# Window attention on one core: the exponential moved ahead of a copy, and another copy moved from ScalarE to VectorE

## The chip, the cores and the metric

The kernel runs on 1 core of one Trainium2 chip. The metric is the device time of one execution in microseconds (us). Engines are written as the profile writes them where rows are quoted: PE is TensorE (PEld its weight loads), DVE is VectorE, ACT is ScalarE, POOL is GpSimd, SP is SyncE.

## The reference

The reference is a chain of four layers on an image batch of 16 x 128 x 56 x 56 in float32. The change lies in the first one. Cut to what matters:

```python
x = x + dwconv3x3(x, pos_w, pos_b)
y = layernorm(x)
q, kv = split(y @ qkv_w + qkv_b)                 # 49 windows of 8 x 8 pixels, 128 channels
idx = top_k(mean(q) @ mean(k).T, 4)              # four windows of keys and values for each window
k_sel, v_sel = gather(kv, idx)                   # 4 x 64 pixels, 4 heads of 32 channels
att = softmax(q_pix * SCALE @ k_sel)             # 64 x 256 for each of 4 heads
o = att @ v_sel
o = (o + dwconv5x5(v)) @ wo_w + wo_b             # "lepe" is the 5 x 5 convolution
x = x + o
x = x + gelu(layernorm(x) @ mlp_w1 + b1) @ mlp_w2 + b2
```

Layers 2 to 4 (deformable convolution with a group norm, a Fourier mixer, quantised convolutions) are not touched.

## The kernel before

Everything is written by hand in per-engine programs with semaphores; each engine runs its own list of instructions strictly in order, so the order in the code is the order on the chip. The function `attention_phase` treats 16 images one after the other. An image has a stage of 49 windows (7 rows of 7, `row` and `v` in the code, n the running number), and after it a tail (output projection, second norm, MLP). The rows 1 to 4 of an image run in a hardware loop of two rows, the others are written out.

One window n passes through the engines like this:

1. GpSimd copies four windows of keys and values into `kvsel` (L996). `kvsel` has two buffers; the copies for n wait until the values of n-2 have been turned (`vt`).
2. TensorE, `scores` (L1075): the scores into one PSUM tensor, `p_scores`. It waits for `sel` (gather) and for `exp` of n-1, since that reads the same PSUM.
3. VectorE, `score_max` (L1315): the negated maximum of each row.
4. ScalarE, `exponent` (L1499): two exponentials from PSUM into `prob`, with the sums in `tot`.
5. VectorE, `invert` (L1321): reciprocal of the sums. ScalarE, `normalise` (L1507): scales `prob`.
6. TensorE, `turn_probs` (L1091): transposes the probabilities into PSUM bank 5; ScalarE, `copy_probs` (L1518): copies them out into `probT`.
7. TensorE, `turn_values` (L1082): transposes the values into PSUM bank 4; `turned_values` (L1513) copies them out into `vT`, 128 x 256.
8. TensorE, `weigh_values` (L1103), two windows later; VectorE, `outputs` (L1331), adds the result to the image.

TensorE's order in window n is: scores of n, weigh_values of n-2, turn_values of n, turn_probs of n-1, then side work: a round of the 5 x 5 convolution (`lepe`, L1115) in windows v = 2 to 6, ten matmul passes of the next image's 3 x 3 convolution (`conv`, L1024) in v = 0 and 1, and a mean (L1033) and a variance (L1038) in v = 3 and 6. VectorE has as side work one tap of the 5 x 5 convolution (`tap`, L1343) in five of seven windows, ahead of `invert`, and behind it taps of the 3 x 3 convolution (`position`, L1262, two each in v = 0 and 1) and parts of the next image's norm. ScalarE has some for the norm (L1460, L1465, L1472, L1454) and a copy of queries (L1493), behind `normalise`.

Of the kernel before, what the change touches and what calls it, by code (L numbers as in the profile page):

```python
# [11 lines left out]
ACT = mybir.ActivationFunctionType  # L12
AX = mybir.AxisListType

C = 128
# [12 lines left out]
def at(i):  # L28

    return START + i  # L30
# [780 lines left out]
def attention_phase(nc, B, x_d, w, out_img):  # L811
    with ExitStack() as ctx:
# [22 lines left out]
        x1 = sb("x1", [C, HW])  # L835
        z = sb("z", [C, HW])
        dev = sb("dev", [C, 2, CPX])
        std = sb("std", [C, 2, CPX])
        y = sb("y", [C, NW, WPX])
        kv = sb("kv", [C, NW, 2, WPX])  # L840
        vpad = sb("vpad", [C, H + 4, W + 4])
        oimg = sb("oimg", [C, HW])
        sq = sb("sq", [C, 2, CPX])

        ysum = sb("ysum", [C, NW])
# [3 lines left out]
        top = sb("top", [NW, 8])  # L849
# [4 lines left out]
        qrow = sb("qrow", [C, 2, NWIN, WPX])  # L854
# [4 lines left out]
        vT = sb("vT", [C, 2, 2, C])  # L859
# [5 lines left out]
        bank = [p_scores[:, k] for k in range(2)] + [ps(f"bank{k}", [C, 512]) for k in range(2, 8)]  # L865
# [4 lines left out]
        S = {n: sem(n) for n in names}  # L870
# [4 lines left out]
        def buf(odd, v):  # L875
            return (odd + v) % 2
# [10 lines left out]
        def share(total, v):  # L887
            return total * v // NWIN
# [350 lines left out]

        @block.vector  # L1240
        def _(dve):
            for n in ("posed tapped x1 dev rn vpad ysum qkmc lcopy top topidx nb rec oc x2 dev2 rn2 z fin".split()):
                dve.sem_inc(S[n], START)
            dve.wait_ge(S["const"], 160)
            for k in range(9):
# [7 lines left out]
            def position(b, c, k):  # L1253

                if k == 0:
                    dve.wait_ge(S["load"], 16 * b + 16)
                    dve.wait_ge(S["moved"], at(NCK * b + c - NCK + 1))
                else:
                    dve.wait_ge(S["posed"], at(DVE_TAPS3 * (NCK * b + c) + k))
                dve.sem_inc(S["issue"], 1)  # L1260
                start = padded[:, bass.ds(c * WIN + 1, WIN), 1:W + 1] if k == 0 else rows(x1n, c)
                dve.scalar_tensor_tensor(out=rows(x1n, c), in0=padded[:, bass.ds(c * WIN + k // 3, WIN), k % 3:k % 3 + W],  # L1262
                                         scalar=taps3[:, k:k + 1], in1=start, op0=ALU.mult, op1=ALU.add).then_inc(S["posed"], 1)
# [48 lines left out]
            def score_max(n, i):  # L1312
                dve.wait_ge(S["s"], at(n + 1))
                dve.wait_ge(S["exp"], at(n - 1))
                dve.tensor_reduce(nmax[:, i, :], p_scores[:, :, 0:TOPK * WPX], AX.X, ALU.max,  # L1315
                                  negate=True).then_inc(S["nb"], 1)

            def invert(n, i):
                dve.wait_ge(S["exp"], at(n + 1))
                dve.wait_ge(S["pn"], at(n - 1))  # L1320
                dve.reciprocal(inv[:, i, :], tot[:, i, :]).then_inc(S["rec"], 1)  # L1321

            def sums(r):
                return oimg[:, bass.ds(r * CPX, CPX)].rearrange("c (r w) -> c r w", w=W)

            def outputs(n, r, v, tapped):

                dve.wait_ge(S["pv"], at(n + 1))
                dve.wait_ge(S["tapped"], at(tapped))
                here = sums(r)[:, :, WIN * v:WIN * (v + 1)]  # L1330
                dve.scalar_tensor_tensor(out=here, in0=bank[6][:, 0:WPX].rearrange("c (r q) -> c r q", q=WIN), scalar=V["lepe_b"],  # L1331
                                         in1=here, op0=ALU.add, op1=ALU.add).then_inc(S["oc"], 1)

            def tap(b, r, k, v):

                if k == 0:
                    dve.wait_ge(S["lepe"], at(NCK * b + r + 1))
                else:
                    dve.wait_ge(S["tapped"], at(DVE_TAPS * (NCK * b + r) + k))
                    dve.wait_ge(S["oc"], at(NW * b + NWIN * r + v - 1))  # L1340
                dve.sem_inc(S["issue"], 1)
                start = bank[7][:, 0:CPX].rearrange("c (r w) -> c r w", w=W) if k == 0 else sums(r)
                dve.scalar_tensor_tensor(out=sums(r), in0=vpad[:, bass.ds(r * WIN + k, WIN), 4:4 + W],  # L1343
                                         scalar=taps5[:, 5 * k + 4:5 * k + 5], in1=start, op0=ALU.mult, op1=ALU.add).then_inc(S["tapped"], 1)
# [25 lines left out]
            def windows(b, more):  # L1370
                def row(r, odd, first, last):
                    for v in range(NWIN):
                        n = b * NW + r * NWIN + v
                        score_max(n, buf(odd, v))
                        done, end = share(DVE_TAPS, v), share(DVE_TAPS, v + 1)
                        if v >= 2:
                            outputs(n - 2, r, v - 2, DVE_TAPS * (NCK * b + r) + done)
                        elif not first:
                            outputs(n - 2, r - 1, v - 2 + NWIN, DVE_TAPS * (NCK * b + r))
                        for k in range(done, end):  # L1380
                            tap(b, r, k, v)
                        invert(n, buf(odd, v))
                        if more:
                            if v == 0:
                                position(b + 1, r, 0)
                                position(b + 1, r, 1)
                            if v == 1:
                                position(b + 1, r, 2)
                                position(b + 1, r, 3)
                            if v == 2:  # L1390
                                residual(b + 1, r)
                            if v == 3 and not first:
                                norm(b + 1, r - 1, 1 - odd)
                            if v == 4:
                                deviation(b + 1, r, odd)
                            if v == 6 and not first:
                                window_sums(b + 1, r - 1)

                each_row(dve, row)
                for v in (NWIN - 2, NWIN - 1):  # L1400
                    outputs(NW * b + NW - NWIN + v, NWIN - 1, v, DVE_TAPS * NCK * (b + 1))
# [39 lines left out]

        @block.scalar
        def _(act):
            for n in ("sq std log log2 kcopy vcopy qc qrow vtc exp pn ptc y sq2 std2 gelu".split()):
                act.sem_inc(S[n], START)
            act.wait_ge(S["zero"], 2)
            act.wait_ge(S["qb"], 1)
# [47 lines left out]
            def exponent(n, i):  # L1495
                act.wait_ge(S["nb"], at(n + 1))
                act.wait_ge(S["pt"], at(n - 1))
                for g in range(2):
                    last = act.activation(prob[:, i, g, :], p_scores[:, g, 0:TOPK * WPX], ACT.Exp,  # L1499
                                          bias=nmax[:, i, g:g + 1], accum_out=tot[:, i, g:g + 1])  # L1500
                last.then_inc(S["exp"], 1)
# [5 lines left out]
                    last = act.activation(prob[:, i, g, :], prob[:, i, g, :], ACT.Copy, scale=inv[:, i, g:g + 1])  # L1507
                last.then_inc(S["pn"], 1)

            def turned_values(n, i):  # L1510
                act.wait_ge(S["vt"], at(n + 1))
                act.wait_ge(S["pv"], at(n - 1))
                act.activation(vT[:, i].rearrange("c g p -> c (g p)"), bank[4][:, 0:2 * C], ACT.Copy).then_inc(S["vtc"], 1)  # L1513

            def copy_probs(n, i):
                act.wait_ge(S["pt"], at(n + 1))
                act.wait_ge(S["pv"], at(n - 1))
# [24 lines left out]
            def windows(b, more):  # L1542
                queries_of_row(b, 0, 0)

                def row(r, odd, first, last):
                    for v in range(NWIN):
                        n = b * NW + r * NWIN + v
                        if not first or v >= 1:
                            copy_probs(n - 1, buf(odd, v + 1))
                        exponent(n, buf(odd, v))  # L1550
                        turned_values(n, buf(odd, v))
                        normalise(n, buf(odd, v))
                        if v == 3 and not last:
                            queries_of_row(b, r + 1, 1 - odd)
                        if more:
                            if v == 1 and not first:
                                log_var(b + 1, r - 1, 1 - odd)
                                deviate(b + 1, r - 1, 1 - odd)
                            if v == 4 and not first:
                                affine(b + 1, r - 1, 1 - odd)  # L1560
                            if v == 5:
                                square(b + 1, r, odd)

                each_row(act, row)
                copy_probs(NW * b + NW - 1, 0)
# [537 lines left out]
```

## Time and profile before

| what | us |
|---|---|
| median of 3 runs | 10336.27 (10332.29 to 10344.95) |
| the profiled execution, its own time | 10334.87 |
| its span | 10333.2 |
| PE busy, share of the span | 7735.3 (75%) |
| DVE busy | 6222.1 (60%) |
| ACT busy | 4817.1 (47%) |
| POOL busy | 4694.5 (45%) |

The spans' shares are averages over four layers with different limits. The attention phase is the first part, up to about 4610 us (its last VectorE work, L1367, starts at 4608.3). In a timeline row the first number is the start in us from the span's start, the second the length of the group; "[0.76 <-issue]" at a row's end is the idle time of the engine before it and what ended it. A group "x8" is eight instructions merged.

### The profile page before, as it was taken

The numbers are of one execution on the slowest core, as the hardware profiler recorded it, in microseconds if no ns is written. First come the engines' busy times: TensorE is split into PE (matmuls) and PEld (weight loads), VectorE is DVE, ScalarE is ACT, GpSimd is POOL, SyncE is SP. The second block draws the span as 40 slices with busy tenths as digits, with TensorE's granted clock in tenths as the row PEclk, the third lists the DMA queues.
The fourth block names the chain that finished last, engine by engine and source line by source line (L and its number), as shares of the span: only waits on it lengthen the run. The fifth ranks groups of instructions, "written<-read, shape, count | busy, mean of one in ns | idle before, by whom it ended". The sixth has DMA issues, their size and how long they took to land. (4 is left out here: it accounts for less than half of the span.)

```text
span 10333.2 us, 197974 instructions
## 1 busy us (share of the span) xinstructions
PE 7735.3 (75%) x53024; PEld 4636.1 (45%) x53024; DVE 6222.1 (60%) x14558; ACT 4817.1 (47%) x11167; POOL 4694.5 (45%) x6816
## 2 busy tenths in 40 slices
PE   6888888888888888865576777777777777766783
PEld 2444443444444444433455555555555555554331
DVE  3444455444444444435677777777777777774664
ACT  3666676666666666652233223332232233322445
POOL 1222222222222222225777777777777777772000
PEclk8999999999999999986788888888788888877886
DMA  2222122222222222216777777777777777773105
GB/s 60 56 56 56 51 55 56 54 62 55 61 61 56 61 56 56 49 42 189 232 244 239 243 239 240 242 232 242 239 241 236 241 241 242 239 216 110 68 0 199
DMA packets 440836, 1450.62 MB, mean 140 GB/s; under 512 B 76840, under 2 KB 78376, under 8 KB 423336
## 3 DMA queue, kind: packets, MB, share of 16 engines
q0 software_dynamic: 284672, 950.76, 31.5%
q1 hardware_dynamic: 152600, 461.58, 15.1%
q10 hardware_dynamic: 2448, 25.69, 0.7%
q8 instruction: 420, 6.88, 0.3%
q14 instruction: 696, 5.70, 0.2%
HBM read 1222.11 MB, written 215.61 MB: 139 GB/s over the span
## 5 line engine op out<-in xcount | busy, mean ns | idle before, releaser
L286 POOL DMA_INDIRECT sa_got<-scratch_table,sa_idx x3456 | 3489.7, 1010 | 1156.6 <-issue 988.4
L361 DVE SCALAR_TENSOR_TENSOR sa_got<-sa_got,sa_frac 128x256 f32<-128x256 f32 x3456 | 1468.9, 480 | 848.5 <-DMA sa_got<-scratch_table,sa_idx 741.7
L996 POOL COPY at_kvsel<-at_kv 128x128 f32 x3136 | 1042.5, 333 | 1966.1 <-issue 1362.7
L533 PE MATMUL sa_p_turn<-sa_ident,sa_smp 128*128 128x128 f32 x3536 | 725.6, 323 | 1082.9 <-DVE sa_smp L367 1078.9
L689 ACT ACTIVATE sa_samp<-sa_p_turn 128x384 f32<-128x384 f32 (+1 forms) x1200 | 580.1, 487 | 2001.2 <-PE sa_p_turn L533 1999.0
L533 PEld LDWEIGHTS sa_p_turn<-sa_ident,sa_smp 128*128 128x128 f32 x3536 | 478.0, 165 | 1306.1 <-issue 1288.5
L367 DVE SCALAR_TENSOR_TENSOR sa_smp<-sa_got,sa_frac 128x128 f32<-128x128 f32 x3456 | 1013.7, 349 | 40.9
L541 PE MATMUL sa_p_conv<-sa_samp,sa_wdcn 128*128 128x256 f32 x3744 | 968.2, 410 | 9.5 <-ACT sa_img L697 9.5
L1075 PE MATMUL at_scores<-at_kvsel,at_qrow 32*64 32x256 f32 x6272 | 539.6, 407 | 549.5 <-issue 371.4
L1499 ACT ACTIVATE at_prob<-at_scores,at_nmax 128x256 f32<-128x256 f32 x1568 | 724.7, 471 | 261.5 <-DVE at_nmax L1315 261.5
L541 PEld LDWEIGHTS sa_p_conv<-sa_samp,sa_wdcn 128*128 128x128 f32 x3744 | 752.1, 216 | 118.3 <-ACT sa_img L697 13.8
L1315 DVE TENSOR_REDUCE at_nmax<-at_scores 128x2 f32<-128x512 f32 x784 | 539.9, 689 | 350.0 <-PE at_scores L1075 342.2
L1507 ACT ACTIVATE at_prob<-at_prob,at_inv 128x256 f32<-128x256 f32 x1568 | 712.8, 502 | 44.4 <-issue 10.2
L1518 ACT ACTIVATE at_probT<-at_bank 128x512 f32<-128x512 f32 x784 | 467.0, 596 | 515.8 <-PE at_bank L1091 506.7
L1007 POOL COPY at_x<-at_x1n 128x448 f32<-128x448 f32 x105 | 59.0, 562 | 1378.7 <-DVE at_z L1367 1378.7
L1075 PEld LDWEIGHTS at_scores<-at_kvsel,at_qrow 32*64 32x64 f32 x6272 | 184.0, 132 | 1081.9 <-issue 1081.7
L1321 DVE RECIPROCAL at_inv<-at_tot 128x2 f32<-128x2 f32 x784 | 130.2, 166 | 818.6 <-ACT at_prob L1499 817.6
L1115 PE MATMUL at_bank<-at_v,at_packed 128*32 128x448 f32 x4480 | 527.6, 553 | 17.2 <-DMA at_v<-scratch_values 17.2
L1091 PE MATMUL at_bank<-at_ident,at_prob 128*128 128x128 f32 x3136 | 481.2, 277 | 21.8 <-ACT at_prob L1507 21.3
L1024 PE MATMUL at_bank<-at_padded,at_diag 128*128 (+1 forms) x1120 | 482.3, 564 | 13.6 <-DMA at_padded<-in_x_pad 13.6
L1810 PE MATMUL qu_bank<-qu_padded,qu_diag_w 128*128 128x448 bf16 x2016 | 400.8, 360 | 73.3 <-DVE qu_padded L1867 43.1
L677 ACT ACTIVATE sa_trow<-sa_p_misc 128x512 f32<-128x512 f32 x416 | 248.9, 598 | 378.8 <-PE sa_p_misc L523 351.0
(224 smaller groups left out, 14107.4 us busy)
## 6 DMA issues: line engine op xcount, KB each, us to landing
at_v<-scratch_values SPq DMA_DIRECT2D x448, 358.0 KB
scratch_table<-sa_trow SPq DMA_DIRECT2D x416, 256.0 KB
sa_got<-scratch_table,sa_idx POOLq DMA_INDIRECT x3456
scratch_values<-at_vpad SPq DMA_DIRECT2D x16, 1800.0 KB
at_padded<-in_x_pad SPq DMA_DIRECT2D x16, 1682.0 KB, 7.1
scratch_after<-at_z SPq DMA_DIRECT2D x16, 1568.0 KB, 6.4
sa_shared<-scratch_after SPq DMA_DIRECT2D x16, 1568.0 KB, 10.1
sa_xin<-scratch_after SPq DMA_DIRECT2D x64, 392.0 KB, 6.0
```

What stands on the lines that cost most here:

```text
L286: pool.indirect_dma_start(out=got[rows, slot, k, :], out_offset=None, in_=tables[j][:, :], in_offset=bass.IndirectOffsetOnAxis(ap=cells[ro ...
L361: last = dve.scalar_tensor_tensor(out=got[rows, slot, k, 0:2 * C], in0=got[rows, slot, k, 2 * C:4 * C], scalar=parts(tap)[:, 0:1], in1=got ...
L367: last = dve.scalar_tensor_tensor(out=smp[rows, g, k, :], in0=got[rows, slot, k, C:2 * C], scalar=parts(tap)[:, 1:2], in1=got[rows, slot, ...
L533: last = pe.transpose(p_turn[(j + t + g) % 2][:, k * TP:k * TP + m], smp[0:m, g, k, :], ident[0:m, 0:m])
L541: last = pe.matmul(p_conv[:, 0:width], wdcn[:, k, :], samp[:, (j + c) % 2, k, 0:width], start=(k == 0), stop=(k == 8))
L689: act.activation(to, src, ACT.Copy).then_inc(S["copied"], 1)
L996: copy = pool.tensor_copy(kvsel[:, buf(odd, v), :, k, :], kv[:, bass.ds(src, 1), :, :].rearrange("c o t p -> c (o t) p"))
L1075: last = pe.matmul(p_scores[h % 2 * WPX:(h % 2 + 1) * WPX, h // 2, 0:TOPK * WPX], qrow[p, odd, v, :], kvsel[p, i, 0, :, :].rearrange("c k ...
L1115: last = pe.matmul(bank[7][32 * g:32 * g + 32, 0:CPX], packed[:, g, k, :], v4[:, odd, g, :].rearrange("c (h w) -> c h w", w=WP)[:, k:k + W ...
L1315: dve.tensor_reduce(nmax[:, i, :], p_scores[:, :, 0:TOPK * WPX], AX.X, ALU.max, negate=True).then_inc(S["nb"], 1)
L1499: last = act.activation(prob[:, i, g, :], p_scores[:, g, 0:TOPK * WPX], ACT.Exp, bias=nmax[:, i, g:g + 1], accum_out=tot[:, i, g:g + 1])
L1507: last = act.activation(prob[:, i, g, :], prob[:, i, g, :], ACT.Copy, scale=inv[:, i, g:g + 1])
```

## The change

ScalarE issues the exponentials of window n before it copies the turned probabilities of n-1, instead of after. The copy of the turned values (`turned_values`, 128 x 256 float32 from PSUM bank 4) moves from ScalarE to VectorE, where it stands behind `outputs` and ahead of `tap` and `invert`. Its waits stay: for `vt` of n and for `pv` of n-2.

```diff
@@ block.vector
+            def turned_values(n, i):
+                dve.wait_ge(S["vt"], at(n + 1))
+                dve.wait_ge(S["pv"], at(n - 1))
+                dve.tensor_copy(vT[:, i].rearrange("c g p -> c (g p)"), bank[4][:, 0:2 * C]).then_inc(S["vtc"], 1)
...
                             outputs(n - 2, r - 1, v - 2 + NWIN, DVE_TAPS * (NCK * b + r))
+                        turned_values(n, buf(odd, v))
                         for k in range(done, end):
                             tap(b, r, k, v)
                         invert(n, buf(odd, v))
@@ block.scalar
-            def turned_values(n, i):
-                act.wait_ge(S["vt"], at(n + 1))
-                act.wait_ge(S["pv"], at(n - 1))
-                act.activation(vT[:, i].rearrange("c g p -> c (g p)"), bank[4][:, 0:2 * C], ACT.Copy).then_inc(S["vtc"], 1)
...
+                        exponent(n, buf(odd, v))
                         if not first or v >= 1:
                             copy_probs(n - 1, buf(odd, v + 1))
-                        exponent(n, buf(odd, v))
-                        turned_values(n, buf(odd, v))
                         normalise(n, buf(odd, v))
```

On ScalarE, in the windows of a loop row, before (L1518 copies turned probabilities, L1499 is the exponential, L1513 copies turned values, L1507 scales):

```order
L1518 ACTIVATE at_probT<-at_bank 128x512
L1496 REGISTER_ALU
L1499 ACTIVATE at_prob,at_tot<-at_scores,at_nmax 128x256 x2
L1513 ACTIVATE at_vT<-at_bank 128x256
L1507 ACTIVATE at_prob<-at_prob,at_inv 128x256 x2
```

The same window after the change, where the lines are L1505 (exponential), L1519 (copy of probabilities) and L1513 (scaling):

```order
L1502 REGISTER_ALU
L1505 ACTIVATE at_prob,at_tot<-at_scores,at_nmax 128x256 x2
L1519 ACTIVATE at_probT<-at_bank 128x512
L1513 ACTIVATE at_prob<-at_prob,at_inv 128x256 x2
```

The exponential now stands first, and the copy of probabilities stands where the copy of values stood, between the exponential and the scaling.

On VectorE, window v = 4 of a loop row, before (L1315 maximum, L1331 outputs, L1343 tap, L1321 reciprocal, L1276 side work):

```order
L1315 TENSOR_REDUCE at_nmax<-at_scores 128x2
L1331 SCALAR_TENSOR_TENSOR at_oimg<-at_bank,at_vec,at_oimg 128x8x8
L1343 SCALAR_TENSOR_TENSOR at_oimg<-at_vpad,at_taps,at_oimg 128x448
L1321 RECIPROCAL at_inv<-at_tot 128x2
L1274 REGISTER_ALU
L1276 TENSOR_TENSOR at_dev<-at_x1n,at_bank 128x448
```

And after, with the same instructions on shifted lines:

```order
L1315 TENSOR_REDUCE at_nmax<-at_scores 128x2
L1336 SCALAR_TENSOR_TENSOR at_oimg<-at_bank,at_vec,at_oimg 128x8x8
L1326 COPY at_vT<-at_bank 128x256
L1348 SCALAR_TENSOR_TENSOR at_oimg<-at_vpad,at_taps,at_oimg 128x448
L1321 RECIPROCAL at_inv<-at_tot 128x2
L1274 REGISTER_ALU
L1276 TENSOR_TENSOR at_dev<-at_x1n,at_bank 128x448
```

One copy has been put between `outputs` and the tap, ahead of the reciprocal. TensorE's and GpSimd's lists stay as they were.

## Rows read from the trace of the kernel before

**Rows 1.** One image's windows: busy time of PE, PEld, DVE, ACT, POOL; clock, DMA.
```profile
1015.00:1194.00 179.00, 154.66 (x1756) 76.14 (x1754) 105.91 (x230) 144.09 (x413) 63.94 (x190) 0.98 0.24 55
```

**Rows 2.** Waits in 1015:1194: who, for whom, us in total, times, longest.
```profile
DVE at_inv L1321 <- ACT at_prob L1499: 49.5, 47, 2.6
...
ACT at_probT L1518 <- PE at_bank L1091: 30.0, 35, 2.7
PE at_scores L1075 <- issue: 21.8, 22, 2.0
```

**Rows 3.** Timeline, ScalarE, from one exponential to the next: start us, length us.
```profile
1114.01 0.47 ACT L1499 ACTIVATE at_prob<-at_scores,at_nmax 128x256 f32<-128x256 f32 x1
...
1114.91 0.39 ACT L1513 ACTIVATE at_vT<-at_bank 128x256 f32<-128x256 f32 x1
1115.35 0.91 ACT L1507 ACTIVATE at_prob<-at_prob,at_inv 128x256 f32<-128x256 f32 x2
...
1117.01 0.60 ACT L1518 ACTIVATE at_probT<-at_bank 128x512 f32<-128x512 f32 x1 [0.29 <-PE at_bank L1091]
1117.50 0.47 ACT L1499 ACTIVATE at_prob<-at_scores,at_nmax 128x256 f32<-128x256 f32 x1
```

**Rows 4.** Timeline, VectorE, in the same window.
```profile
1115.06 0.17 DVE L1321 RECIPROCAL at_inv<-at_tot 128x2 f32<-128x2 f32 x1 [0.86 <-ACT at_prob L1499]
1115.85 0.69 DVE L1315 TENSOR_REDUCE at_nmax<-at_scores 128x2 f32<-128x512 f32 x1 [0.62 <-PE at_scores L1075]
```

**Rows 5.** Timeline, TensorE, seven windows in a row.
```profile
1097.19 0.66 PE L1075 MATMUL at_scores<-at_kvsel,at_qrow 32*64 32x256 f32 x8
...
1108.14 0.66 PE L1075 MATMUL at_scores<-at_kvsel,at_qrow 32*64 32x256 f32 x8
...
1111.63 0.66 PE L1075 MATMUL at_scores<-at_kvsel,at_qrow 32*64 32x256 f32 x8 [0.76 <-issue]
...
1115.13 0.66 PE L1075 MATMUL at_scores<-at_kvsel,at_qrow 32*64 32x256 f32 x8 [0.76 <-issue]
...
1116.37 0.60 PE L1091 MATMUL at_bank<-at_ident,at_prob 128*128 128x128 f32 x4
1116.90 0.96 PE L1115 MATMUL at_bank<-at_v,at_packed 128*32 128x448 f32 x8
1117.79 1.02 PE L1038 MATMUL at_bank<-at_sq,at_mean_of 128*128 128x448 f32 x2
1118.74 0.66 PE L1075 MATMUL at_scores<-at_kvsel,at_qrow 32*64 32x256 f32 x8
...
1120.43 2.42 PE L1024 MATMUL at_bank<-at_padded,at_diag 128*128 x6
1122.78 0.66 PE L1075 MATMUL at_scores<-at_kvsel,at_qrow 32*64 32x256 f32 x8
...
1124.46 1.67 PE L1024 MATMUL at_bank<-at_padded,at_diag 128*128 x4
```

**Rows 6.** Timeline, GpSimd: first gather copy of three windows that run unhindered.
```profile
1090.23 0.30 POOL L996 COPY at_kvsel<-at_kv 128x128 f32 x1 [4.61 <-issue]
...
1093.41 0.30 POOL L996 COPY at_kvsel<-at_kv 128x128 f32 x1 [0.62 <-issue]
...
1096.57 0.30 POOL L996 COPY at_kvsel<-at_kv 128x128 f32 x1 [0.62 <-issue]
```

**Rows 7.** Groups by form: VectorE copies out of PSUM, a later stage; mean ns after the bar.
```profile
L410 DVE COPY sa_half<-sa_p_prod 128x448 f32<-128x448 f32 x112 | 69.2, 619 | 33.1 <-PE sa_p_prod L577 33.0
...
L410 DVE COPY sa_freq<-sa_p_prod 128x112 f32<-128x112 f32 x16 | 4.4, 272 | 0.0
```

**Rows 8.** Timeline, VectorE, second window of a row: reciprocal to next maximum.
```profile
1100.62 0.17 DVE L1321 RECIPROCAL at_inv<-at_tot 128x2 f32<-128x2 f32 x1 [0.40 <-ACT at_prob L1499]
...
1101.86 0.69 DVE L1262 SCALAR_TENSOR_TENSOR at_x1n<-at_padded,at_taps,at_x1n  x1 [0.24 <-DVE at_x1n L1262]
1102.46 0.68 DVE L1315 TENSOR_REDUCE at_nmax<-at_scores 128x2 f32<-128x512 f32 x1
```

More of the change, by code:

```diff
@@ L1241, in _ @@
         def _(dve):
-            for n in ("posed tapped x1 dev rn vpad ysum qkmc lcopy top topidx nb rec oc x2 dev2 rn2 z fin".split()):
+            for n in ("posed tapped x1 dev rn vpad ysum qkmc lcopy top topidx nb rec vtc oc x2 dev2 rn2 z fin".split()):
                 dve.sem_inc(S[n], START)
@@ L1443, in _ @@
         def _(act):
-            for n in ("sq std log log2 kcopy vcopy qc qrow vtc exp pn ptc y sq2 std2 gelu".split()):
+            for n in ("sq std log log2 kcopy vcopy qc qrow exp pn ptc y sq2 std2 gelu".split()):
                 act.sem_inc(S[n], START)
```

## Prediction

> **What bounds the kernel now.** I read the stretch of one image's windows first, then who waits there, then one window on each engine. In these 179 us ScalarE is busy 144 us, TensorE 155, VectorE 106 and GpSimd 64 [rows 1]. No engine is full, so something goes round in a circle. The waits say which engines take part [rows 2]: ScalarE stands 30.0 us before the copy of turned probabilities, for TensorE; TensorE stands 21.8 us before the scores; VectorE stands 49.5 us in 47 windows, 1.05 us each, before the reciprocal, for the exponential.
>
> The circle can be followed start by start. The exponential of a window starts at 1114.01 and the scaling at 1115.35 [rows 3]; between them lies the reciprocal at 1115.06 [rows 4], 1.05 us after the exponential, and 0.29 us ahead of the scaling. TensorE turns the scaled probabilities at 1116.37 [rows 5], 1.02 later; their copy starts at 1117.01, 0.64 later; the next exponential at 1117.50, 0.49 later [rows 3]. 1.05 + 0.29 + 1.02 + 0.64 + 0.49 = 3.49 us. The scores of two such windows are indeed 3.50 us apart (1111.63 to 1115.13 [rows 5]). The copy of the values, at 1114.91 for 0.39 us, ends at 1115.30: it stands beside the reciprocal, and both end just before the scaling. Taking it away alone therefore frees nothing; what holds the exponential up is the copy of probabilities ahead of it, while its maximum has been ready: the maximum starts at 1115.85 and lasts 0.69 [rows 4], so an exponential could start at about 1116.56, not at 1117.50.
>
> Some windows are held by TensorE instead. From the scores at 1115.13 to the next at 1118.74 it works without a gap: scores, values, the turn at 1116.37, the convolution round at 1116.90, the variance at 1117.79 [rows 5].
>
> **What the change does, part by part.** *The exponential goes first.* The circle above is cut: the exponential waits for its own maximum, and the copy of probabilities follows it. The new circle is exponential to next scores 1.12 (1114.01 to 1115.13), scores to maximum 0.72, maximum to exponential 0.71 (its 0.69 and 0.02 for the hand-over) [rows 3 to 5]: 2.55 us. That is shorter than what TensorE needs, so TensorE's own order becomes the bound in most windows. The scaling starts 0.90 + 0.49 = 1.39 us after the exponential now (exponential's and copy's slots, [rows 3]) instead of 1.34, and the turn, 1.02 later, at 2.41. TensorE comes to that turn 1.12 + 1.24 = 2.36 after the exponential (1.24 is 1115.13 to 1116.37). Nearly level: at most 0.05 us a window.
>
> *The value copy on VectorE.* No copy of 128 x 256 from PSUM is in the trace on VectorE. The nearest are 619 ns for 448 columns and 272 for 112 [rows 7]; these are its bounds, and between them 256 columns are 272 + 144 x 347/336 = 0.42 us, the value I take. Its cover is VectorE's wait before the reciprocal. From the start of the maximum, VectorE would do the maximum, outputs, the copy and a tap: 0.69 + 0.28 (64 columns from PSUM; an estimate, about the 0.27 of 112 columns) + 0.42 + 0.69 (as the tap at 1101.86 [rows 8]), less 4 x 0.08 by which neighbours overlap (that tap would end at 1102.55, the next instruction starts at 1102.46 [rows 8]), is 1.76 us. The reciprocal can't start before 0.71 + 1.05 = 1.76 either. So the copy fits into the idle time and costs nothing; without that cover it would be 0.42 x 49 = 21 us an image, more than the change can win. At 0.62 us it would delay the reciprocal by about 0.2 in the windows with a tap; where this comes through, in about two of seven, it is 0.3 to 0.4 a row, some 35 to 45 us in all.
>
> The Trainium skill ("VectorE: DVE Perf Modes", Specifications) says that ScalarE sits closer to PSUM and VectorE closer to SBUF, which speaks against moving this copy. The rows agree in sign only: 0.39 us on ScalarE [rows 3], about 0.42 on VectorE [rows 7], and by either the sum is the same, since the copy lies in idle time.
>
> *Window by window*, for the seven from 1097.19 to 1122.78, which take 25.59 us now [rows 5]:
> - v = 1 to 3 took 10.95 (1097.19 to 1108.14); v = 3 is like v = 6 below, 3.61, which leaves 7.34 for v = 1 and 2. TensorE's scores-to-convolution 1.68 (1122.78 to 1124.46) and the convolution's 1.67 make 3.35 for v = 1. In v = 2 VectorE is late: its two position taps in v = 1 put the next maximum 1.84 after the reciprocal [rows 8]. From scores of v = 1: 0.72 + 0.71 + 1.05 + 1.84 + 0.71 + 1.12 = 6.15 to the scores of v = 3.
> - v = 3 stays at 3.61 and v = 6 at 3.61: TensorE's, 1.77 to the round (1115.13 to 1116.90), 0.89, 0.95.
> - v = 4 and 5 took 3.49 and 3.50. TensorE's part is 1.77 + 0.89 = 2.66; for v = 5 I take 2.70, since the norm's side work on ScalarE may reach into it.
> - v = 0 stays at 4.04: 1.69 to the convolution, 2.35 for its six passes, no gap.
>
> The sum is 6.15 + 3.61 + 2.66 + 2.70 + 3.61 + 4.04 = 22.77, so 2.82 less a row, 19.7 in seven rows.
>
> *What gives some back.* GpSimd comes to a stop of 4.61 us where its loop goes round [rows 6]. Its unhindered pace is 3.16 us a window (1093.41 to 1096.57, [rows 6]), slower than windows of 2.7, faster than those of 3.6 and 4.0; over a row 7 x 3.16 = 22.1 against 22.77. It keeps up, but runs less far ahead, and the stop then shows more: I take 1.4 us an image (bounds 0 and 3). 19.7 - 1.4 = 18.3 an image, 275 for 15 images. The last image has no convolution ahead, so its windows are all of the 3.49 kind and become GpSimd's 3.16: 0.33 x 49 = 16. For hand-overs that the tighter windows add I take off 6 (0.05 a row, the spread between equal windows, 112 rows). 275 + 16 - 6 = 285 us. 10334.87 - 285 = 10050. The median of the runs is 1.4 us above the profiled execution, which changes nothing. The granted clock is already 0.98 of 2.4 GHz there [rows 1]; TensorE gets fewer gaps, and I count nothing for it.
>
> **The rivals.** *GpSimd becomes the bound.* Its copies take 64/190 = 0.337 us on average [rows 1] against 0.30 in undisturbed rows [rows 6]. If VectorE, fuller now, stretches each of the four from 0.30 to 0.375, 0.3 a window in sum, the pace is 3.46 and a loop row takes 24.2 instead of 22.8: 1.45 x 4 rows x 16 = 93 us less gained, 10145. For it: 3.16 leaves 3% in a row. Against: two buffers, and between copies 0.45 us of idle that a longer copy can use up. The Trainium skill ("SBUF — State Buffer", Who interferes with whom) has a rule for it: a VectorE instruction with two SBUF inputs shuts GpSimd's reads out, one with a single PSUM input doesn't. By it the added copy does no harm, but the taps do, more densely; it is the mechanism of this rival, and the longer mean agrees.
>
> *Slower: the reciprocal is stuck behind the copy.* VectorE runs in order, and the copy waits for TensorE's turn of the values. If it ended later than computed by D, the tap, the reciprocal and with them the scaling come later. VectorE's round is then 1.76 + D, and 0.82 to the next maximum with one piece of side work (0.21 + 0.61, estimate from [rows 8] less one tap and its wait): 2.58 + D, which passes 3.49 from D = 0.91 on. At D = 1.2 it is 3.78, or 0.29 x 784 windows = 227 us, 10560. Against it: the values are turned 0.98 us after the scores started (estimate: 1.24 less a turn of two blocks), before VectorE gets there.
>
> *No change.* The gain is eaten: TensorE waits for the scaling, which now stands behind a copy that itself waits for TensorE. It needs the copy to wait for its turn: turned at 1.24 + 0.64 = 1.88 after the scores, wanted at 0.72 + 0.71 + 0.90 = 2.33. There is 0.45 to spare, so only an unseen delay on TensorE of that size in every window does it; the time is then about 10335.
>
> **Chances.** My forecast 0.65 (its own range 10010 to 10100, by the long copy on one side, and by no stop of GpSimd and no late v = 2 on the other: 1.4 + 7 x 0.14 = 2.4 an image); GpSimd, wholly or in part, 0.25; no change 0.03; slower 0.04; more gain than that, 0.03. The range 10000 to 10185 takes in the first two, with half again of GpSimd's price. About 0.2% (20 us) is what a measurement of this kernel tells from no change: faster 0.93, same 0.03, slower 0.04.
>
> **What would show it.** Right: the windows of v = 4 and 5 at about 2.7 between scores, those of v = 0, 3 and 6 unchanged; the copy at about 0.42 us in front of the tap; ScalarE's wait before the copy of probabilities gone, its new wait before the exponential, for the maximum; TensorE's wait before the scores mostly gone. Wrong: windows at an even 3.2 to 3.5 with TensorE waiting for the gather; a reciprocal later than 1.1 us after its exponential in most windows; a copy over 0.6 us.

## The result and the profile after

| | us |
|---|---|
| before, median of 3 runs | 10336.27 (10332.29 to 10344.95) |
| after, median of 3 runs | 10039.23 (10036.95 to 10040.84) |
| ratio | 0.9711, interval 0.9689 to 0.9733 |
| the profiled execution after, its own time | 10039.23 (span 10037.6) |

The change made the kernel 2.9% faster, 297 us by the medians. The prediction was 10050, with a range of 10000 to 10185. Nearly the whole difference lies in the attention phase: its last VectorE work ended at 4609.0 us before and ends at 4316.2 after, 292.8 of the 295.6 us between the two profiled executions.

One image's windows now take 162 us. The row answers to [rows 1] (PE, PEld, DVE, ACT, POOL busy; clock, DMA):

```profile
1224.00:1386.00 162.00, 154.05 (x1736) 75.25 (x1738) 120.09 (x277) 123.88 (x364) 65.32 (x190) 0.98 0.27 62
```

TensorE is busy as long as before, 154 us, but in 162 us instead of 179: 95% of the stretch. ScalarE lost 20 us (the copies of the values), VectorE gained 14.

The waits of that stretch (us in total, times, longest), against [rows 2]:

```profile
ACT at_prob L1505 <- DVE at_nmax L1315: 51.8, 30, 15.9
...
DVE at_nmax L1315 <- PE at_scores L1075: 34.0, 24, 9.4
...
DVE at_inv L1321 <- ACT at_prob L1505: 9.1, 16, 0.8
PE at_scores L1075 <- POOL at_kvsel L996: 5.2, 3, 3.3
```

ScalarE hardly waits for TensorE's turned probabilities any more (13.5 us in the whole run, against 506.7 before); it waits for the maximum. VectorE's wait before the reciprocal fell from 49.5 us to 9.1: the copy and an earlier exponential have filled it. What VectorE waits for now is the scores, that is TensorE. The last row, TensorE waiting for GpSimd's gather, stood at 1.6 us in one wait before. Of its 5.2 us, 3.3 are the price of the loop (below); the other two waits, 0.9 and 1.0, lie in the image's last row, where TensorE has no rounds and is ahead of GpSimd.

ScalarE and VectorE in window v = 4 of a loop row, which answer to [rows 3, 4]. ScalarE:

```profile
1336.75 0.47 ACT L1505 ACTIVATE at_prob<-at_scores,at_nmax 128x256 f32<-128x256 f32 x1 [0.79 <-DVE at_nmax L1315]
...
1337.66 0.59 ACT L1519 ACTIVATE at_probT<-at_bank 128x512 f32<-128x512 f32 x1
1338.14 0.91 ACT L1513 ACTIVATE at_prob<-at_prob,at_inv 128x256 f32<-128x256 f32 x2
...
1339.60 0.47 ACT L1505 ACTIVATE at_prob<-at_scores,at_nmax 128x256 f32<-128x256 f32 x1
```

VectorE:

```profile
1336.03 0.69 DVE L1315 TENSOR_REDUCE at_nmax<-at_scores 128x2 f32<-128x512 f32 x1 [0.95 <-PE at_scores L1075]
1336.64 0.27 DVE L1336 SCALAR_TENSOR_TENSOR at_oimg<-at_bank,at_vec,at_oimg 128x64 f32 x1
1336.83 0.41 DVE L1326 COPY at_vT<-at_bank 128x256 f32<-128x256 f32 x1
1337.16 0.68 DVE L1348 SCALAR_TENSOR_TENSOR at_oimg<-at_vpad,at_taps,at_oimg  x1
1337.81 0.17 DVE L1321 RECIPROCAL at_inv<-at_tot 128x2 f32<-128x2 f32 x1
```

The exponential starts 0.72 us after its maximum, the copy of probabilities 0.91 after the exponential, the scaling 1.39 after it. The copy of the values takes 0.41 us, and the reciprocal still starts 1.06 us after the exponential.

TensorE over a loop row, scores to scores, which answers to [rows 5]:

```profile
1321.36 0.66 PE L1075 MATMUL at_scores<-at_kvsel,at_qrow 32*64 32x256 f32 x8
1325.39 0.66 PE L1075 MATMUL at_scores<-at_kvsel,at_qrow 32*64 32x256 f32 x8
1328.68 0.66 PE L1075 MATMUL at_scores<-at_kvsel,at_qrow 32*64 32x256 f32 x8
1331.65 0.66 PE L1075 MATMUL at_scores<-at_kvsel,at_qrow 32*64 32x256 f32 x8 [0.23 <-issue]
1335.30 0.66 PE L1075 MATMUL at_scores<-at_kvsel,at_qrow 32*64 32x256 f32 x8
1337.97 0.66 PE L1075 MATMUL at_scores<-at_kvsel,at_qrow 32*64 32x256 f32 x8
1340.71 0.66 PE L1075 MATMUL at_scores<-at_kvsel,at_qrow 32*64 32x256 f32 x8
1344.37 0.66 PE L1075 MATMUL at_scores<-at_kvsel,at_qrow 32*64 32x256 f32 x8
```

The seven windows take 4.03, 3.29, 2.97, 3.65, 2.67, 2.74 and 3.66: 23.01 us for the row, against 25.59. The windows v = 0, 3 and 6, which TensorE held before, are within 0.05 of where they were; v = 4 and 5 have fallen from 3.5 to 2.7.

### The profile page after: what moved, and what is told of

Same layout as the page of the kernel before. It is cut to its first block and busy times, and to the rows that moved or that the text cites. A ratio compares the mean times of both kernels' runs of the same rounds, so it can differ in the third digit from the quotient of the medians.

```text
span 10037.6 us, 197974 instructions
## 1 busy us (share of the span) xinstructions
PE 7735.5 (77%) x53024; PEld 4640.9 (46%) x53024; DVE 6459.3 (64%) x15342; ACT 4495.8 (45%) x10383; POOL 4724.9 (47%) x6816
## 5 line engine op out<-in xcount | busy, mean ns | idle before, releaser
L996 POOL COPY at_kvsel<-at_kv 128x128 f32 x3136 | 1077.6, 345 | 1707.2 <-issue 1480.0
L1505 ACT ACTIVATE at_prob<-at_scores,at_nmax 128x256 f32<-128x256 f32 x1568 | 727.9, 470 | 839.9 <-DVE at_nmax L1315 832.8
L1315 DVE TENSOR_REDUCE at_nmax<-at_scores 128x2 f32<-128x512 f32 x784 | 539.3, 688 | 608.0 <-PE at_scores L1075 600.3
L1513 ACT ACTIVATE at_prob<-at_prob,at_inv 128x256 f32<-128x256 f32 x1568 | 713.6, 513 | 7.0 <-DVE at_inv L1321 5.1
L1519 ACT ACTIVATE at_probT<-at_bank 128x512 f32<-128x512 f32 x784 | 467.2, 596 | 13.6 <-PE at_bank L1091 13.5
L1372 DVE SCALAR_TENSOR_TENSOR at_z<-at_bank,at_vec,at_x 128x448 f32<-128x448 f32 x112 | 76.6, 684 | 510.4 <-PE at_bank L1163 510.4
```

What stands on the lines that cost most here:

```text
L996: copy = pool.tensor_copy(kvsel[:, buf(odd, v), :, k, :], kv[:, bass.ds(src, 1), :, :].rearrange("c o t p -> c (o t) p"))
```

## The experiments

Eight kernels ran, each timed against the kernel before on the same chip (its median lay between 10329 and 10337 in them).

**One half alone: the exponential.** The exponential goes first, the copy of the values stays on ScalarE.

```diff
+                        exponent(n, buf(odd, v))
                         if not first or v >= 1:
                             copy_probs(n - 1, buf(odd, v + 1))
-                        exponent(n, buf(odd, v))
                         turned_values(n, buf(odd, v))
```

> The exponential goes first, the copy of the turned values stays on ScalarE, now behind the copy of probabilities. Theory (the order of the exponential is what cut the circle; the move of the copy only keeps the scaling on time): nearly the whole gain stays. The scaling starts 0.90 + 0.49 + 0.43 = 1.82 us after the exponential instead of 1.39, so TensorE waits about 0.45 us for it in the short windows: about 1 us a row, 112 us, more than after the change: 10150. Rival (the gain comes from taking work off ScalarE): near the kernel before, 10300 to 10340.

Measured: 10114.24, ratio 0.9792 (0.9776 to 0.9808). Three quarters of the gain (219 of 297 us) come from the order alone; what is missing is 75 us where I had put 112. It is the time by which the scaling comes later. ScalarE in a window v = 4 of this kernel:

```profile
1366.42 0.47 ACT L1499 ACTIVATE at_prob<-at_scores,at_nmax 128x256 f32<-128x256 f32 x1 [0.78 <-DVE at_nmax L1315]
...
1367.33 0.59 ACT L1518 ACTIVATE at_probT<-at_bank 128x512 f32<-128x512 f32 x1
1367.81 0.39 ACT L1513 ACTIVATE at_vT<-at_bank 128x256 f32<-128x256 f32 x1
1368.07 0.92 ACT L1507 ACTIVATE at_prob<-at_prob,at_inv 128x256 f32<-128x256 f32 x2
```

The scaling starts 1.65 us after the exponential, against 1.39; the copy between them needs only 0.26 us of ScalarE's time before the next one starts, less than the 0.43 I had put in. TensorE's next turns and scores:

```profile
1367.63 0.66 PE L1075 MATMUL at_scores<-at_kvsel,at_qrow 32*64 32x256 f32 x8
1369.04 0.66 PE L1091 MATMUL at_bank<-at_ident,at_prob 128*128 128x128 f32 x4
1370.65 0.66 PE L1075 MATMUL at_scores<-at_kvsel,at_qrow 32*64 32x256 f32 x8
1372.16 0.66 PE L1091 MATMUL at_bank<-at_ident,at_prob 128*128 128x128 f32 x4
1374.58 0.66 PE L1075 MATMUL at_scores<-at_kvsel,at_qrow 32*64 32x256 f32 x8
```

The turn comes 1.41 us after the scores at 1367.63, and 1.51 after those at 1370.65, where 1.24 is its place when nothing is waited for. The two windows take 3.02 and 3.93, against 2.74 and 3.66 after the full change, 0.28 and 0.27 more: the 0.26 by which the scaling is later. In the second it is the late turn; in the first the late scaling pushes ScalarE's next exponential, for which the scores at 1370.65 wait.

**The other half alone: the copy.** The copy is on VectorE; ScalarE keeps `copy_probs` ahead of `exponent`.

```diff
-                        exponent(n, buf(odd, v))
                         if not first or v >= 1:
                             copy_probs(n - 1, buf(odd, v + 1))
+                        exponent(n, buf(odd, v))
                         normalise(n, buf(odd, v))
```

> The copy of the turned values is on VectorE, the exponential stays behind the copy of probabilities. Theory: the circle of 3.49 us (exponential, reciprocal, scaling, turn, copy, exponential) is whole, and the copy had only stood beside the reciprocal: same as before, 10336 within 20 us. Rival (relief of ScalarE): most of the gain, 10040 to 10150.

Measured: 10339.06, ratio 1.0004 (0.9994 to 1.0014). Relief of ScalarE by itself is worth nothing. The windows are still 3.49 us apart:

```profile
1112.70 0.47 ACT L1505 ACTIVATE at_prob<-at_scores,at_nmax 128x256 f32<-128x256 f32 x1
...
1114.03 0.91 ACT L1513 ACTIVATE at_prob<-at_prob,at_inv 128x256 f32<-128x256 f32 x2 [0.32 <-DVE at_inv L1321]
...
1115.69 0.60 ACT L1519 ACTIVATE at_probT<-at_bank 128x512 f32<-128x512 f32 x1 [0.29 <-PE at_bank L1091]
1116.19 0.47 ACT L1505 ACTIVATE at_prob<-at_scores,at_nmax 128x256 f32<-128x256 f32 x1
```

From 1112.70 to 1116.19 it is the old circle, with the scaling 1.33 after the exponential although nothing stands between them: there it waits for the reciprocal. So the move is worth 0 alone and 75 us (10114 to 10039) once the exponential goes first. Whether the copy could as well have stayed on ScalarE, behind the scaling, was not tried.

**The copy made twice.**

```diff
+                dve.wait_ge(S["spare"], at(n - 1))
+                dve.tensor_copy(spare[:, i], bank[4][:, 0:2 * C]).then_inc(S["spare"], 1)
                 dve.tensor_copy(vT[:, i].rearrange("c g p -> c (g p)"), bank[4][:, 0:2 * C]).then_inc(S["vtc"], 1)
```

> After the change, with the copy of the turned values made twice on VectorE (once more into a spare tile), 0.34 to 0.42 us more in each window. Theory: one copy filled VectorE's idle time ahead of the reciprocal, so the second one makes the reciprocal late by about 0.35 us in the windows with a tap; TensorE then waits for the scaling: about 0.8 us a row, 10130. Rival (TensorE's order bounds the windows with room on VectorE): 10040 to 10055.

Measured: 10103.79, ratio 0.978 (0.9764 to 0.9796): 65 us more than after the change, so VectorE has no room left for a second copy. One window of its VectorE:

```profile
1329.07 0.69 DVE L1316 TENSOR_REDUCE at_nmax<-at_scores 128x2 f32<-128x512 f32 x1 [1.11 <-PE at_scores L1076]
...
1329.87 0.41 DVE L1328 COPY at_spare<-at_bank 128x256 f32<-128x256 f32 x1
1330.20 0.41 DVE L1329 COPY at_vT<-at_bank 128x256 f32<-128x256 f32 x1
...
1331.12 0.16 DVE L1322 RECIPROCAL at_inv<-at_tot 128x2 f32<-128x2 f32 x1
```

A copy takes 0.33 us from start to start. The reciprocal now stands 2.05 us after the maximum, where one copy has 1.78. The sum that I had made for one copy, 1.76, is right, and it leaves about nothing over.

**The copy behind the reciprocal.**

```diff
-                        turned_values(n, buf(odd, v))
                         for k in range(done, end):
                             tap(b, r, k, v)
                         invert(n, buf(odd, v))
+                        turned_values(n, buf(odd, v))
```

> After the change, with VectorE's copy of the turned values behind the reciprocal instead of ahead of the tap. Theory: ahead of the reciprocal it was free; behind it, it delays the next maximum by 0.34 us where side work follows (v = 0, 1, 4): about 0.6 us a row, 67 us, 10105. Rival (the copy holds the reciprocal and the scaling up where it stands): faster than after the change by the 0.05 us a window of the late turn or more, 10000 to 10035.

Measured: 10052.42, ratio 0.9724 (0.9708 to 0.9741), 13 us above the change, which the two intervals don't tell apart; neither side is borne out. The reciprocal is no earlier (still 1.05 us after the exponential), so the copy did not hold it up where the change has it. Behind the reciprocal it costs about a fifth of what I had expected, by the trace: a loop row takes 23.13 us, against 23.01, so 0.12 more where I had 0.6. A window v = 2 of its VectorE:

```profile
1336.04 0.27 DVE L1336 SCALAR_TENSOR_TENSOR at_oimg<-at_bank,at_vec,at_oimg 128x64 f32 x1
1336.57 0.69 DVE L1348 SCALAR_TENSOR_TENSOR at_oimg<-at_vpad,at_taps,at_oimg  x1 [0.26 <-issue]
1337.21 0.17 DVE L1321 RECIPROCAL at_inv<-at_tot 128x2 f32<-128x2 f32 x1
1337.30 0.42 DVE L1326 COPY at_vT<-at_bank 128x256 f32<-128x256 f32 x1
1337.63 0.67 DVE L1269 SCALAR_TENSOR_TENSOR at_x1n<-at_bank,at_vec,at_x1n 128x448 f32 x1
```

Between outputs and the tap there are 0.26 us of idle time, for the tap waits until the outputs are written; in the change the copy fills them. Here it fills part of another gap, between the reciprocal and the side work: the side work starts 0.42 us after the reciprocal, and in this window of the change it started 0.31 after it, so the copy puts it off by 0.11 and not by 0.34.

**The rows written out, after and before.** GpSimd's stop in the loop looked dearer than forecast. In both kernels the hardware loop over rows goes; order and computation stay.

```diff
-            row(0, 0, True, False)
-            with engine.Fori(0, (NWIN - 3) // 2) as j:
-                row(2 * j + 1, 1, False, False)
-                row(2 * j + 2, 0, False, False)
-            row(NWIN - 2, 1, False, False)
-            row(NWIN - 1, 0, False, True)
+            for r in range(NWIN):
+                row(r, r % 2, r == 0, r == NWIN - 1)
```

> After the change, with the hardware loop over rows 1 to 4 written out in all engines' programs; computation and order unchanged. Theory: the loop's turn stops GpSimd for 4.8 us, TensorE then waits 3.3 us for the gather and loses 1.9 more at the lower clock after it, 5.2 us an image: 10039 - 83 = 9956, perhaps a little less since GpSimd's copies follow faster in rows that are written out. Rival (the stop comes from the gather's start-up or from instruction loading, and shows elsewhere): 10030 to 10045.

> The kernel before, with the rows written out in the same way. Theory: before, GpSimd ran further ahead and the stop cost about 2.0 us an image (two windows of 5.38 and 4.24 instead of 3.61 and 4.04): 10336 - 32 = 10304, so that the stop's price rose by about 3 us an image through the change. Rival (the stop costs the same 5 us in both): 10255.

Measured: 9933.11, ratio 0.9608 (0.9592 to 0.9624), and 10298.97, ratio 0.9967 (0.9955 to 0.998). The loop cost 106 us after the change (10039.23 less 9933.11) and 38 before (10336.55 less 10298.97). After the change, GpSimd stops where the loop turns:

```profile
1288.50 0.29 POOL L996 COPY at_kvsel<-at_kv 128x128 f32 x1 [0.45 <-issue]
1293.60 0.29 POOL L996 COPY at_kvsel<-at_kv 128x128 f32 x1 [4.80 <-issue]
```

and TensorE with it:

```profile
1292.08 1.02 PE L1038 MATMUL at_bank<-at_sq,at_mean_of 128*128 128x448 f32 x2
1296.39 0.87 PE L1075 MATMUL at_scores<-at_kvsel,at_qrow 32*64 32x256 f32 x8 [3.29 <-POOL at_kvsel L996]
1298.42 3.97 PE L1024 MATMUL at_bank<-at_padded,at_diag 128*128 x6
1302.32 0.66 PE L1075 MATMUL at_scores<-at_kvsel,at_qrow 32*64 32x256 f32 x8
```

The scores at 1296.39 wait 3.29 us for the gather, and the convolution after them takes 3.97 us instead of 2.42 [rows 5], for the granted clock falls after this idle time: it is 0.71 of 2.4 GHz on average in the window that follows, between 1.00 on both sides, and 0.50, the lower of its two levels (1.2 GHz), from 1299 to 1301 (the clock is the third number from the end):

```profile
1283.00:1292.00 9.00, 8.99 (x120) 4.18 (x116) 7.25 (x18) 8.22 (x25) 2.45 (x8) 1.00 0.01 4
...
1296.40:1302.30 5.90, 5.90 (x36) 3.12 (x36) 2.84 (x6) 2.30 (x7) 2.53 (x8) 0.71 0.63 128
1302.30:1308.60 6.30, 6.04 (x73) 3.07 (x72) 5.08 (x12) 4.48 (x14) 2.04 (x6) 1.00 0.00 0
```

The two windows take 6.94 and 5.92 us (medians over 14 images), 5.2 more than their like (3.65 and 4.04), and 15 x 5.2 is 78 of the 106 us. The passes were slower than 2.42 in 13 of 15 turns; before the change, where TensorE had been idle for 1.5 to 1.9 us there, in one. Of the rest, 17 us lie in the last image, whose windows run at GpSimd's pace; its copies follow each other every 0.67 us instead of 0.75 in rows that are written out, and its windows' stage went from 153.3 to 136.3 us. Another 17 lie in the other windows of the first 15 images, mostly v = 2, and with the rows written out their tails are 7 longer. The kernel after the change, with its rows written out, is faster than every kernel above; its row, in the place of the one above:

```profile
1291.23 0.66 PE L1071 MATMUL at_scores<-at_kvsel,at_qrow 32*64 32x256 f32 x8
...
1314.08 0.66 PE L1071 MATMUL at_scores<-at_kvsel,at_qrow 32*64 32x256 f32 x8
```

From 1291.23 to 1314.08 it is 22.85 us, against 22.77 forecast and 23.01 in the loop.

**A round of TensorE's work left out, after and before.**

```diff
-                        if not last and v >= 2:
+                        if not last and v >= 2 and v != 3:
                             lepe(b, r + 1, 1 - odd, [v - 2])
```

> After the change, rows written out, and TensorE's second round of the 5 x 5 convolution (window v = 3, 0.89 us) left out in rows 1 to 6, so one fifth of that convolution's packed taps is missing from the sums there. Theory (TensorE's order bounds the windows after the change): v = 3 falls from 3.66 to 2.77 us, 0.89 x 6 rows x 15 images = 80 us: 9933 - 80 = 9853. Rival (another engine or circle sets these windows): less than 20 us.

> The kernel before, rows written out, with the same round left out. Theory (the circle of 3.49 us bounds the windows before, TensorE only by 0.12 in v = 3): 0.12 x 6 x 15 = 11 us: 10299 - 11 = 10288. Rival (TensorE bounded the kernel before as well): 80 us, 10219.

Both have their rows written out as above. Measured: 9845.48, ratio 0.9529 (0.9513 to 0.9544), so 88 us less than with the round, of which some 7 are the chip's (the kernel before took 10329.37 beside it and 10336.55 beside the other); and 10294.13, ratio 0.9963 (0.9949 to 0.9977), 5 us less, within the noise. The same 0.89 us of TensorE were worth about 81 us after the change and next to nothing before. In the window v = 3, after the change:

```profile
1274.74 0.66 PE L1071 MATMUL at_scores<-at_kvsel,at_qrow 32*64 32x256 f32 x8
...
1277.43 0.66 PE L1071 MATMUL at_scores<-at_kvsel,at_qrow 32*64 32x256 f32 x8
```

It takes 2.69 instead of 3.66 us; before the change it fell from 3.61 to 3.49, the circle's time, and no further. So in this window TensorE's order is now the bound by a wide margin, where the circle had stood 0.12 us behind it.

## Why the prediction was right

**The circle and where it was cut.** Shown by both halves: the order of the exponential alone gives 219 us, the move alone gives none, and there the window keeps the 3.49 us to the hundredth. The waits changed as forecast, and TensorE became the bound: shown for v = 3 by leaving out the round, and for v = 4 and 5 by TensorE's rows after the change, where it works without a gap.

**The copy's price.** 0.42 us was estimated, 0.41 measured (412 ns on average over 784). That it is free holds: the reciprocal is 1.05 to 1.06 us after the exponential as before. My list of its cover missed one part: beside the wait for the exponential it fills the 0.26 us between outputs and the tap. The Trainium skill ("VectorE: DVE Perf Modes", Specifications) places ScalarE closer to PSUM; the traces agree in sign, 0.39 against 0.41 us, and it changed nothing here.

**Window by window.** The row came to 23.01 instead of 22.77. All windows but v = 2 are right within 0.06. v = 2 takes 2.97, where 2.80 was summed. The chain that I had summed for v = 1 and 2 is the one that bounds them: the scores at 1331.65 start 0.10 us after the last exponential of v = 2. Its links came out within 0.02, except for the first. From the scores of v = 1 (1325.39) to their maximum it is 0.82 us and not 0.72, for VectorE is still at the second position tap of v = 0:

```profile
1325.47 0.69 DVE L1262 SCALAR_TENSOR_TENSOR at_x1n<-at_padded,at_taps,at_x1n  x1 [0.25 <-DVE at_x1n L1262]
1326.21 0.69 DVE L1315 TENSOR_REDUCE at_nmax<-at_scores 128x2 f32<-128x512 f32 x1
```

So v = 1 and 2 together take 6.26 us and not 6.15: I had VectorE's lateness in v = 2 and missed it in v = 1. The moved copy is not the cause, for with it still on ScalarE (the first experiment) it is 0.82 us as well; nor is GpSimd, whose last copy for the scores at 1331.65 ended 1.1 us ahead of them. With the rows written out the second position tap starts 0.15 us after the first one's end instead of 0.25; there v = 2 takes 2.80 and the whole row 22.85. Why it starts sooner there was not looked into.

**What gives some back.** This term was mis-sized: 1.4 us an image for the loop's stop. Before, the two windows at the turn took 5.38 and 4.24 us where others of their kind take 3.61 and 4.04: 2.0 too many. After, they are 5.2 too many. So 3.2 us were given back, over my upper bound of 3. The window in which TensorE waits for the gather accounts for 1.5 of them (3.3 too many instead of 1.8), close to my 1.4; the other 1.7 are the window behind it (1.9 instead of 0.2), where the clock is lower, and for the clock I had counted nothing.

**The sum.** From the first maximum of image 1 to that of image 16 it was 4197.4 us before and is 3928.2 after: 269 for 15 images, or 17.9 an image, where 18.3 was summed; the last image brings the total to 293, where 275 + 16 - 6 = 285 was. That it fits is in part chance. From its first scores to its last an image's windows gave 16.0 (179.2 to 163.2): the rows with rounds gave about a quarter of a microsecond less each than forecast and the stop took 1.8 more, while the last row, in which TensorE has no rounds, gave 3.7 instead of 2.8. The end of the windows and the tail, which I had left at nothing, gave the other 1.9. The last image gave 23 us in its windows instead of 16; three of its seven rows are not in the loop, where GpSimd's pace, by which I had priced all seven, is quicker.

**The rivals.** GpSimd became the bound in part: at the stop, in the last windows of an image, and in the last image's loop rows. Its copies did stretch under a fuller VectorE, to 65.3/190 = 0.344 us in that stretch against 0.337, but the idle time between copies took it up; with the rows written out they average 0.356 us, and the row takes 22.85. The rule of the Trainium skill ("SBUF — State Buffer", Who interferes with whom) agrees in sign. A late reciprocal and no change didn't come: the reciprocal keeps its 1.05 us, and v = 4 and 5 run at TensorE's pace. But the late reciprocal was nearer than I had it: 0.98 us after the scores is where the turn of the values starts, not where it ends. In the window v = 4 above it ends at 1.41 and the copy starts at 1.53, so 0.12 us were to spare; in 784 windows the copy waited for the turn once, for 0.3 us.

## What to carry to other kernels

Where engines work round in a circle, follow it start by start in one period; an instruction that stands beside another wait on the circle (here the copy beside the reciprocal) is worth nothing until the circle is cut elsewhere, and then it may be worth a quarter of the gain. Before moving work to an engine that waits, add up its instructions between the two events that bound it; the second copy, with no room left, cost 65 us. And after a circle is cut, look at the next slow place that it had covered: the turn of a hardware loop on the engine that feeds the others cost 38 us before the change and 106 after it.

## What the hardware showed that was not expected

- The turn of the loop of two rows leaves GpSimd idle for 4.8 us (4.6 before, [rows 6]), with its next copies already free to go: the values that they wait for had been turned at 1288.05. That the loop is the cause is shown by writing it out. Why the turn takes so long was not tried, but the trace has a hint: in each of the 16 stops two DMA packets of the instruction queue (q14, 8 KB each) start, 0.7 to 1.0 and 3.0 to 3.3 us after GpSimd's last copy, and with the rows written out there are none at that place. They look like instructions being loaded for GpSimd; the packets don't name their engine, so it is not shown.
- TensorE's idle time of 3.3 us was followed by a window at a mean clock of 0.71, in which six passes took 3.97 instead of 2.42 us. In two of the 15 turns, after 3.1 and 3.3 us of idle time, they took 2.42 all the same; what decides it is open.
- On VectorE, an instruction that waits for the one just ahead of it starts 0.26 us after its end; an independent one starts about 0.08 before that end. A copy put in such a gap takes only what is left over.
